# A gated delta-rule layer: the output's delta product moved to the second PSUM bank, the key's state product waiting for the state alone, and a new order of steps

## What was changed

The product of qk with delta in `b3` goes to the first half of `SC1` instead of the second half of `SC0`, with a count of its own on the same semaphore: the state's update waits for the product of kdec with delta, the output's sum for both. In `b1` of chunks 1 to 3 the key's product with the state waits for the state alone; the query's product, which writes `SC1`, still waits for the output of the chunk before. The list of steps has a new order, with some steps at another number of rounds ahead.

```diff
--- before.py
+++ after.py
@@ -60,17 +60,18 @@
 
 
     return [
-        (("z",), 0), (("split", 1), 2), (("lv", 11), 0), (("tap", V0_, 0), 1), (("lv", 0), 1), (("b1", 0), 0),
-        (("qk", 0), 1), (("lv", 1), 1), (("b2", 0), 0), (("vtr", 0), 1), (("b3", 0), 0), (("tap", V1_, 1), 1),
-        (("lv", 2), 1), (("b1", 1), 0), (("load",), 2), (("split", 3), 2), (("tap", K_, 2), 2), (("tap", K_, 1), 2),
-        (("lv", 3), 1), (("zsplit",), 1), (("qk", 1), 1), (("b2", 1), 0), (("proj", V0_), 2), (("b3", 1), 0),
-        (("decay",), 2), (("lv", 4), 1), (("tap", K_, 0), 2), (("b1", 2), 0), (("tap", V1_, 0), 1), (("lv", 5), 1),
-        (("b2", 2), 0), (("vtr", 1), 1), (("tap", V0_, 2), 2), (("b3", 2), 0), (("lv", 6), 1), (("tap", V0_, 1), 2),
-        (("b1", 3), 0), (("lv", 7), 1), (("place",), 1), (("b2", 3), 0), (("b3", 3), 0), (("proj", V1_), 2),
-        (("lv", 8), 1), (("stats",), 2), (("on",), 0), (("ktr",), 2), (("proj", Q_), 2), (("lv", 9), 1),
-        (("kdec",), 1), (("proj", K_), 3), (("oT",), 0), (("tap", Q_, 2), 2), (("tap", Q_, 1), 2), (("lv", 10), 1),
-        (("split", 2), 3), (("tap", Q_, 0), 2), (("kback",), 2), (("tap", V1_, 2), 2), (("y",), 0), (("wo",), 1),
-        (("split", 0), 4), (("exp", 0), 2), (("kk", 0), 2), (("exp", 1), 2), (("kk", 1), 2), (("compact",), 2),
+        (("z",), 0), (("tap", V0_, 2), 1), (("lv", 11), 0), (("lv", 0), 1), (("b1", 0), 0), (("tap", V0_, 1), 1),
+        (("split", 2), 2), (("tap", V0_, 0), 1), (("lv", 1), 1), (("b2", 0), 0), (("tap", V1_, 2), 1),
+        (("b3", 0), 0), (("decay",), 2), (("qk", 0), 1), (("lv", 2), 1), (("b1", 1), 0), (("qk", 1), 1),
+        (("tap", V1_, 1), 1), (("split", 3), 2), (("tap", K_, 2), 2), (("vtr", 0), 1), (("lv", 3), 1),
+        (("split", 0), 3), (("b2", 1), 0), (("lv", 4), 1), (("b3", 1), 0), (("b1", 2), 0), (("lv", 5), 1),
+        (("tap", V1_, 0), 1), (("b2", 2), 0), (("lv", 6), 1), (("exp", 0), 2), (("place",), 1), (("b3", 2), 0),
+        (("b1", 3), 0), (("tap", K_, 1), 2), (("lv", 7), 1), (("b2", 3), 0), (("tap", K_, 0), 2), (("stats",), 1),
+        (("proj", V0_), 2), (("b3", 3), 0), (("lv", 8), 1), (("on",), 0), (("ktr",), 2), (("proj", V1_), 2),
+        (("vtr", 1), 1), (("lv", 9), 1), (("proj", Q_), 2), (("oT",), 0), (("tap", Q_, 2), 2), (("split", 1), 3),
+        (("tap", Q_, 1), 2), (("tap", Q_, 0), 2), (("proj", K_), 3), (("zsplit",), 1), (("kback",), 2),
+        (("lv", 10), 1), (("y",), 0), (("load",), 2), (("kdec",), 1), (("kk", 0), 2), (("kk", 1), 2), (("wo",), 1),
+        (("compact",), 2), (("exp", 1), 2),
     ]
 
 
@@ -812,7 +813,7 @@
                     elif s[0] == "kdec":
                         wait(pool, key_done, at.done())
                         wait(pool, st_in, at.done(0, 16))
-                        wait(pool, so_full[CPS - 1], at.done(1))
+                        wait(pool, so_full[CPS - 1], at.done(1, 2, 1))
                         pool.tensor_tensor(kdec[:], bc(key[f][:], 2, [P, CPS, VPH, P]),
                                            bc(st[f][:, KSC, :].rearrange("q (c p) -> q c p", p=VPH), 3,
                                               [P, CPS, VPH, P]), ALU.mult).then_inc(kdec_done, 1)
@@ -830,8 +831,10 @@
                 pe.sem_inc(pj_full, 4 * BEFORE)
                 pe.sem_inc(qs_full, CPS * BEFORE)
                 pe.sem_inc(dl_full, CPS * BEFORE)
+                for s in so_full:
+                    pe.sem_inc(s, 2 * BEFORE)
                 for s in (ktr_full, kback_full, *kk_full, *vtr_full, *lv_full, *z_full, *ks_full,
-                          *so_full, oT_full, *y_full):
+                          oT_full, *y_full):
                     pe.sem_inc(s, BEFORE)
                 pe.wait_ge(const_in, 64)
 
@@ -934,16 +937,19 @@
                     elif s[0] == "b1":
                         c = s[1]
                         if c:
-                            wait(pe, o_done[c - 1], at.done())
+                            wait(pe, s_done[c - 1], at.done())
                         else:
                             wait(pe, sz_done, at.done())
                             if f:
                                 wait(pe, s_done[CPS - 1], at.done(1))
                             else:
                                 wait(pe, s_zero, at.done())
-                        for k, full in ((0, ks_full[c]), (1, qs_full)):
-                            pe.matmul(SC[k][:, 0:2 * P], kq[f][:, c, k, :], state[:].rearrange("q p j -> q (p j)"),
-                                      start=True, stop=True).then_inc(full, 1)
+                        pe.matmul(SC[0][:, 0:2 * P], kq[f][:, c, 0, :], state[:].rearrange("q p j -> q (p j)"),
+                                  start=True, stop=True).then_inc(ks_full[c], 1)
+                        if c:
+                            wait(pe, o_done[c - 1], at.done())
+                        pe.matmul(SC[1][:, 0:2 * P], kq[f][:, c, 1, :], state[:].rearrange("q p j -> q (p j)"),
+                                  start=True, stop=True).then_inc(qs_full, 1)
                     elif s[0] == "b2":
                         c = s[1]
                         if c == 0:
@@ -960,10 +966,11 @@
                             wait(pe, kdec_done, at.done())
                         wait(pe, delta_done[c], at.done())
                         for p in range(VPH):
-                            pe.matmul(SC[0][:, p * P:(p + 1) * P], kdec[:, c, p, :], delta[:, p, :],
-                                      start=True, stop=True)
+                            mm = pe.matmul(SC[0][:, p * P:(p + 1) * P], kdec[:, c, p, :], delta[:, p, :],
+                                           start=True, stop=True)
+                        mm.then_inc(so_full[c], 1)
                         for p in range(VPH):
-                            mm = pe.matmul(SC[0][:, (2 + p) * P:(3 + p) * P], qk[f][:, 2 * c + p, :], delta[:, p, :],
+                            mm = pe.matmul(SC[1][:, p * P:(p + 1) * P], qk[f][:, 2 * c + p, :], delta[:, p, :],
                                            start=True, stop=True)
                         mm.then_inc(so_full[c], 1)
                     elif s[0] == "oT":
@@ -1160,7 +1167,7 @@
                             dve.tensor_tensor(halves(off[:, u, :]), per_head(0), halves(decay[:, u, 0:P]), ALU.mult)\
                                .then_inc(off_done, 1)
                             return
-                        wait(dve, so_full[CPS - 1], at.done(2))
+                        wait(dve, so_full[CPS - 1], at.done(2, 2))
                         dve.tensor_tensor(halves(qk[f][:, u, :]), per_head(1), halves(decay[:, u, 1:P + 1]), ALU.mult)\
                            .then_inc(qk_done[i], 1)
                     elif s[0] == "compact":
@@ -1224,7 +1231,7 @@
                         ins.then_inc(rhs_done[c], 1)
                     elif s[0] == "b3":
                         c = s[1]
-                        wait(dve, so_full[c], at.done())
+                        wait(dve, so_full[c], at.done(0, 2, 1))
                         if c:
                             wait(dve, s_done[c - 1], at.done())
                         elif f:
@@ -1237,8 +1244,9 @@
                                 scalar=st[f][:, EGC, 2 * c + p:2 * c + p + 1], in1=SC[0][:, p * P:(p + 1) * P],
                                 op0=ALU.mult, op1=ALU.add)
                         ins.then_inc(s_done[c], 1)
+                        wait(dve, so_full[c], at.done(0, 2))
                         dve.tensor_tensor(o[:, 2 * c:2 * c + 2, :].rearrange("q p j -> q (p j)"), o_in[:]
-                                          .rearrange("q p j -> q (p j)"), SC[0][:, 2 * P:4 * P], ALU.add)\
+                                          .rearrange("q p j -> q (p j)"), SC[1][:, 0:2 * P], ALU.add)\
                            .then_inc(o_done[c], 1)
                     elif s[0] == "on":
                         wait(dve, orn_done, at.done())
```

## The computation

```python
def step(state, inp):
    q_t, k_t, v_t, b_t, d_t = inp
    Sk = jnp.einsum('bhi,bhipj->bhpj', k_t, state)
    delta = (v_t - Sk) * b_t[..., None]
    upd = jnp.einsum('bhi,bhpj->bhipj', k_t, delta)
    state = state * d_t[:, :, None, :, None] + upd
    o = jnp.einsum('bhi,bhipj->bhpj', q_t, state)
    return (state, o)
...
out = _rmsnorm(out, norm_w).reshape(Bn, Tn, NV * DV)
out = out * jax.nn.silu(z)
y = out @ W_out.T
...
x = x + s * g
```

## Baseline

| what | before |
|---|---|
| median of 3 runs | 6177.34 us (6173.04 to 6190.01) |
| the profiled execution | 6174.93 us, span 6173.0 us |
| TensorE matmul busy | 5457.5 us (88%) |
| VectorE busy | 4261.5 us (69%) |
| ScalarE busy | 3071.2 us (50%) |
| GpSimd busy | 1339.6 us (22%) |
| mean granted TensorE clock | 0.971 |

### One profiled run, no edit

How to read it: one execution, slowest core, us unless ns; L and a number is a source line. 1 busy time by engine, 2 the same in 40 slices (tenths; PEclk the granted TensorE clock), 3 DMA queues, 4 the chain that set the end, 5 groups by cost and what they waited for, 6 DMA issues and landing times. The chain is left out here.

```text
span 6173.0 us, 237122 instructions
## 1 busy us (share of the span) xinstructions
PE 5457.5 (88%) x100930; PEld 4203.0 (68%) x100930; DVE 4261.5 (69%) x8494; ACT 3071.2 (50%) x9389; POOL 1339.6 (22%) x1047
## 2 busy tenths in 40 slices
PE   4299979999999999999999999999999999999995
PEld 1187757776777777676767777777777677777774
DVE  6733347777777777777777777777777777777775
ACT  2133345555555555555555555555555555555553
POOL 0000012222222222222222222222222222222221
PEclk7599989999999999999999999999999999999998
DMA  1100010000000010000000000000000000000002
GB/s 35 58 7 8 9 29 17 24 13 24 17 17 24 13 24 17 24 13 24 17 24 16 21 17 24 17 21 17 20 22 17 21 17 24 17 21 17 24 17 92
DMA packets 198572, 135.69 MB, mean 22 GB/s; under 512 B 46656, under 2 KB 180544, under 8 KB 197056
## 3 DMA queue, kind: packets, MB, share of 16 engines
q1 hardware_dynamic: 195328, 116.01, 7.1%
q10 hardware_dynamic: 2176, 4.19, 0.2%
HBM read 108.63 MB, written 11.53 MB: 19 GB/s over the span
## 5 line engine op out<-in xcount | busy, mean ns | idle before, releaser
L790 POOL TENSOR_SCALAR_AFFINE_SELECT decay<-decay 128x1024 f32<-128x1024 f32 x130 | 144.0, 1107 | 3501.2 <-DMA decay<-g_rows 3501.2
L1136 DVE SCALAR_TENSOR_TENSOR conv<-raw,cw,conv 128x512 f32<-128x512 f32 x1167 | 880.3, 754 | 6.3 <-ACT conv L1026 1.7
L1235 DVE SCALAR_TENSOR_TENSOR state<-state,st,SC 128x128 f32<-128x128 f32 x1024 | 310.2, 344 | 655.1 <-PE SC L966 655.0
L945 PE MATMUL SC<-state,kq 128*128 128x256 f32 x2048 | 581.9, 407 | 154.4 <-DVE o L1240 120.8
L1099 ACT ACTIVATE o_squares<-o 128x128 f32<-128x128 f32 x1024 | 308.2, 302 | 757.7 <-DVE o L1240 757.7
L1082 ACT ACTIVATE o_in<-SC,st 128x128 f32<-128x128 f32 x1024 | 319.6, 363 | 407.9 <-PE SC L945 407.9
L945 PEld LDWEIGHTS SC<-state,kq 128*128 128x128 f32 x2048 | 348.3, 190 | 235.8 <-DVE o L1240 161.4
L981 PE MATMUL SC<-o,wo 128*128 128x512 f32 x1024 | 473.2, 605 | 9.0 <-DVE o L1251 5.4
L1074 ACT ACTIVATE sz<-SC 128x512 f32<-128x512 f32 x256 | 152.9, 597 | 657.3 <-PE SC L842 657.3
L869 PEld LDWEIGHTS LV<-w_c,u_c 32*32 32x32 f32 x33024 | 341.5, 105 | 202.4 <-issue 199.7
L842 PE MATMUL PJ<-xhi,w_hi 128*128 128x512 f32 x1042 | 460.5, 442 | 20.9 <-DVE w_lo L1121 20.9
(11 more groups left out here) (168 smaller groups left out, 12710.5 us busy)
## 6 DMA issues: line engine op xcount, KB each, us to landing
decay<-g_rows SPq DMA_DIRECT2D x260, 256.0 KB, 4.3
w_raw<-in_w_kqv SPq DMA_DIRECT2D x17, 512.0 KB, 3.9
z_raw<-in_w_z SPq DMA_DIRECT2D x17, 256.0 KB, 4.1
wo<-in_w_out SPq DMA_DIRECT2D x17, 256.0 KB, 2.9
ffn_gate<-fg SPq DMA_DIRECT2D x8, 512.0 KB, 3.1
xb<-in_xT SPq DMA_DIRECT2D x8, 512.0 KB, 4.8
gb<-ffn_gate SPq DMA_DIRECT2D x8, 512.0 KB, 5.9
out<-gb ACTq DMA_DIRECT2D x8, 512.0 KB, 6.0
```

Source lines behind the costliest of these rows:

```text
L945: pe.matmul(SC[k][:, 0:2 * P], kq[f][:, c, k, :], state[:].rearrange("q p j -> q (p j)"), start=True, stop=True).then_inc(full, 1)
L1136: dve.scalar_tensor_tensor(out=conv_out(f, x), in0=frm, scalar=cw[:, x, tap:tap + 1], in1=conv_out(f, x), op0=ALU.mult, op1=ALU.add)\
L1235: ins = dve.scalar_tensor_tensor(out=state[:, p, :], in0=state[:, p, :], scalar=st[f][:, EGC, 2 * c + p:2 * c + p + 1], in1=SC[0][:, p * P ...
```

## A guess before measuring

TensorE, in queue order, was nearest to a limit: a round is its products plus short waits. Saved and new waits gave 1 us shorter to 0.6 us longer; middle 0.25 us shorter, about 35 us over 128 rounds: 6140 us, between 5990 and 6270.

## Measured

New time over old: 1.0246, so slower.

| what | before | after |
|---|---|---|
| median | 6180.35 us (6173.04 to 6190.01, 4 runs) | 6332.48 us (6322.96 to 6343.82, 4 runs) |
| ratio, 95% interval | | 1.0246 (1.0222 to 1.0269) |
| the profiled execution | 6174.93 us, span 6173.0 us | 6328.51 us, span 6326.4 us |
| TensorE matmul busy | 5457.5 us (88%) | 5526.6 us (87%) |
| mean granted TensorE clock | 0.971 | 0.957 |

The change made the kernel slower by 2.5%, 152 us, where a small gain was forecast. The first lines of after answer to the earlier trace rows: the key's state product with its idle time (a group of the page), and the affine select, once a round (the query of its line).

What follows compares the result with a forecast made beforehand.

Steps and rivals of the forecast that it cites:

- levels fill the waits for delta: TensorE's waits for delta in the new order: levels would fill them, counted as a gain, with no separate size given.
- The wait for the output's sum: TensorE at the state products between chunks: about 0.9 us a wait, up to 120 us in all, would be taken away.
- The wait for the state's update behind chunks 1 and 2: TensorE behind those chunks' delta products: no level left, VectorE busy with qk and two taps; 0.4 to 0.9 us each lost.
- ScalarE's wait for the decay rows: Early decay exponentials ahead of the last chunk: holds it up about 1 us a round, giving 6270 us; slower overall 0.35.

## Review

### Why the prediction was wrong

**The main cause.** The prediction forecast a small gain, 6140 us between 5990 and 6270; the kernel took 6332.5 us, 2.5% more than before. The new order puts level 4 right behind level 3 and level 6 right behind level 5, with one short product between. A level is 64 products and 64 weight loads in 0.75 us. TensorE's instructions come in packets of 16 KB while it runs, and TensorE goes on about 2.4 us after such a packet starts; two levels in about 2 us use up what it has, and it stops in the middle of the second, where one packet of instructions ends. Such a boundary lay inside level 4 in 112 of 128 rounds in both kernels; with the level 3.74 us behind level 3 none made a stop, with 1.33 us 66 did. The idle time that no semaphore ends rose from 89.8 to 224.7 us, by 134.9 us where the kernel lost 152. With the old order of steps and the rest of the change the kernel took 6080.3 us, so it is the order that costs.

Halving the number of instructions in levels 4 and 6, with the columns and the order left alone, brought the changed kernel to 6118.8 us, against 6134.3 us for the kernel before shortened the same way. Putting the same two levels close together in the kernel before raised its idle time at the even levels from 16.0 to 123.5 us and its time by 4.1%, part of that by another wait. The prediction had no term for this; it counted the levels in the gaps as a gain ("levels fill the waits for delta"). Its sum also has a slip that decides nothing: the middle between 1 us shorter and 0.6 us longer is 0.2 us a round, 26 us over 128 rounds, and not 0.25 and 35.

**The wait for the output's sum: mechanism right.** The prediction said that the split of the two products takes away up to 120 us of waiting between chunks. With the old order and only this split the kernel took 6080.3 us, ratio 0.9866 (0.9847 to 0.9885), some 88 us less, and the wait was gone from the list.

**The wait for the state's update behind chunks 1 and 2: there, but smaller and not for the reason given.** The prediction expected 0.4 to 0.9 us each, as no level stands there any more and VectorE has other work to do first. It came 221 times, 59.8 us in all, 0.27 us each, and took back half of the 120.8 us. VectorE was not behind: in the round shown it waited itself for TensorE's product, and so it did 98 and 116 times in 127 rounds behind these two chunks. What TensorE waits for is the update's own 0.60 us.

```profile
3010.11 0.60 DVE L1242 SCALAR_TENSOR_TENSOR state<-state,st,SC 128x128 f32<-128x128 f32 x2 [0.19 <-PE SC L969]
...
3010.78 0.70 PE L947 MATMUL SC<-state,kq 128*128 128x256 f32 x2 [0.25 <-DVE state L1242]
```

**Levels in the waits for delta: wrong.** The prediction let levels 4 and 6 fill TensorE's wait for delta in chunks 1 and 2. Other products hid it there before: a projection and a transpose. TensorE waited for delta once a round in both kernels, in the one chunk with no product of its own between `b2` and `b3`: chunk 3 before, 60.6 us in all, and chunk 0 after, 72.3 us. So the levels saved nothing there, and they brought the stops.

**ScalarE's wait for the decay rows: there, but not what set the time.** The prediction gave this wait about 1 us a round as the strongest way to a slower kernel. It did arise. Lines of the timeline after the change: the last qk, the select of the decay rows, and the exponentials behind their wait.

```profile
3006.05 0.68 DVE L1171 TENSOR_TENSOR qk<-TP,decay 128x512 f32<-128x512 f32 x1
...
3013.09 1.09 POOL L791 TENSOR_SCALAR_AFFINE_SELECT decay<-decay 128x1024 f32<-128x1024 f32 x1 [24.91 <-DMA decay<-g_rows]
...
3014.29 1.28 ACT L1057 ACTIVATE decay<-decay,st 128x128 f32<-128x128 f32 x4 [0.48 <-POOL decay L791]
```

The select came 7.04 us behind the start of that qk, against 7.89 us before. Over the span ScalarE waited 129.5 us there, but in the round shown TensorE stood in level 6 meanwhile, between 3013.86 and 3014.90 us. With the exponentials moved back to the end the kernel's ratio to before was 1.0238 (1.0216 to 1.026) against 1.0246 (1.0222 to 1.0269). With the number of instructions in levels 4 and 6 halved, and most stops gone, TensorE's wait for the scaled query product rose to 133.0 us from 46.2, and ScalarE's wait for the decay rows from 129.5 to 225.4 us. The rise lies in the last chunk, 15.9 to 103.0 us; 0.88 us each of 117 times, near the 1 us that the prediction gave it. This fits a second loss that the first covered. That it would go with both undone was not tried.

**The rest.** From the trace's records of every round, TensorE's waits grew by 0.86 us a round (the stops 1.02, the scaled query product 0.17, delta and the gate 0.09 each, less 0.47 between chunks and 0.03 at the inverse's product); the round grew by 1.18 by the same count. The other 0.3 us is the difference of two things: TensorE's products were busy 0.57 us a round longer, and its gaps of under 150 ns, which count as no wait, were 0.25 us shorter. In the rounds the stretches at half the granted clock, 1.2 instead of 2.4 GHz, rose from 44 to 239 us. The windows of one such place, with the busy time of each engine and the granted clock (PEclk):

```profile
core 0: us, PE busy (x) PEld busy (x) DVE busy (x) ACT busy (x) POOL busy (x), PEclk, DMA share, GB/s
...
1361.40:1368.30 6.90, 5.34 (x211) 4.49 (x197) 5.22 (x14) 2.57 (x9) 0.00 (x0) 1.00 0.20 54
1368.40:1371.80 3.40, 3.40 (x71) 2.50 (x72) 0.82 (x4) 1.70 (x7) 1.09 (x1) 0.50 0.17 51
1371.80:1378.60 6.80, 6.42 (x158) 5.34 (x158) 4.71 (x11) 3.96 (x15) 1.41 (x1) 1.00 0.02 5
```

In the stretch ahead of the fall TensorE stood 1.30 us inside level 4. All 64 low stretches of the changed kernel's rounds begin at most 10 us behind a stop, and so do all 9 of the kernel before, all 9 with the old order (51 us of low clock) and all 50 in the kernel before with its levels put close (205 us); moments taken at even distances stand so close behind a stop in 17 to 31% of cases. With half as many instructions in levels 4 and 6 it is 5 of 18 (106 us), so stops are not all that the clock falls behind, and its sum does not follow theirs: with levels 4 and 6 put apart again it was 133 us, with fewer stops than the old order has. What the low clock alone cost was not isolated; part of the 0.57 us may be its.

### What to carry to other kernels

Steps made of many tiny TensorE instructions should not follow one another closely, and work with few instructions belongs between them: here two levels of 128 instructions that started 1.33 and 1.49 us apart stopped in 155 of the 224 cases in which a packet ended inside the second, and none stopped at 3.74 us. No safe distance came out: some stops were left at 1.74 to 3.12 us too. Idle time whose releaser is "issue" and that starts in the middle of a group, where no wait can stand, is to be compared with the instruction packets of the DMA queues before any order of steps is judged by its semaphores alone; if it comes back at the same instruction in every turn of a loop, as here in 16 heads of 16, it is the code and not the data. When a change has three parts, the part that moves other work is to be timed apart: here it cost nearly 4% and hid a gain of 1.3%.

### What the runs showed of the hardware

TensorE's instructions are read from memory while the kernel runs. The kernel before and the changed one each read 822 packets of 16 KB on the instruction queue q8; with 128 TensorE instructions fewer a round, and nothing else changed, it was 743. The Trainium skill (Trainium Architecture — The Big Picture, The software stack) says that the instruction streams are moved into each engine's instruction memory when the program is loaded; that section does not speak of reads later on. Here 813 of the 822 packets stand in the rounds, six in most of them, so for this kernel's stream the measurement decides.

The transfer of the decay rows, which lies beside most stops, does not make them. A packet took 1082 ns on average with the rows being read at the same time and 1085 ns without in the changed kernel, 1046 and 1071 ns in the kernel before. Of the 189 stops of the changed kernel 163 had the rows under way. But in the kernel before with its levels put close 40 of the 57 stops in level 4 came without them, and in the changed kernel with the levels apart again level 6 had a packet's end inside it in 96 of 128 rounds, with the rows under way in every one, and not one stop.

A distance of 1.74 us between two levels, as in the old order with the split waits, gave few stops: 35.4 us in levels 3, 5 and 7 together over 127 rounds, against 173.5 us in levels 4 and 6 with 1.33 and 1.49 us. The distance alone does not settle it: in the kernel before with its levels put close, level 6 started 2.09 us behind level 5 and still stopped 36 times, 37.2 us. Where exactly the edge lies was not measured.
